# Graph network of four layers: the operands of long VectorE passes in two stages, and GpSimd's memsets in two others

**Profile.** How to read it: one execution, slowest core, us unless ns; L and a number is a source line. 1 busy time by engine, 2 the same in 40 slices (tenths; PEclk the granted TensorE clock), 3 DMA queues, 4 the chain that set the end, 5 groups by cost and what they waited for, 6 DMA issues and landing times. The chain is left out here.

```text
span 6706.0 us, 72784 instructions
## 1 busy us (share of the span) xinstructions
PE 4800.0 (72%) x18455; PEld 2650.4 (40%) x18455; DVE 4429.9 (66%) x7915; ACT 2411.4 (36%) x6652; POOL 3729.1 (56%) x3983
## 2 busy tenths in 40 slices
PE   0111478855699999969997888556577878787876
PEld 0100355534344455446664444222233334444443
DVE  4100488755688888789996666466566767666666
ACT  0100477755433333335553333222222224333333
POOL 1777200045366666400005888788787757777777
PEclk9555698877899999989996555555578777777666
DMA  9000133334344444379994333344455552222221
GB/s 349 21 7 13 61 109 107 113 103 117 93 83 83 83 86 86 71 198 286 282 288 105 82 83 82 85 110 108 105 139 146 146 123 62 65 65 64 63 62 42
DMA packets 845867, 733.47 MB, mean 109 GB/s; under 512 B 545388, under 2 KB 552514, under 8 KB 845328
## 3 DMA queue, kind: packets, MB, share of 16 engines
q1 hardware_dynamic: 543408, 519.54, 27.5%
q0 software_dynamic: 102464, 90.84, 8.4%
q10 hardware_dynamic: 199584, 118.45, 5.8%
HBM read 455.90 MB, written 276.55 MB: 109 GB/s over the span
## 5 line engine op out<-in xcount | busy, mean ns | idle before, releaser
L1367 POOL DMA_INDIRECT df_hs<-u,keep_idx x396 | 514.3, 1299 | 828.5 <-POOLq L243 708.1
L806 POOL DMA_INDIRECT den_xd<-t,keep_gather x224 | 231.5, 1034 | 796.0 <-DMA xd<-den_xd 728.2
L884 POOL DMA_INDIRECT sc_xg<-t,keep_gather x396 | 448.1, 1132 | 389.6 <-DVE sc_h L196 210.7
L1367 POOL DMA_INDIRECT hd_gat<-u,keep_idx x396 | 473.9, 1197 | 163.1 <-issue 117.6
L1900 POOL DMA_INDIRECT out_x<-hd_x,keep_scat_out x396 | 460.5, 1163 | 150.2 <-issue 119.6
L798 POOL DMA_INDIRECT t<-keep_ptr_pay,keep_scat_ptr x396 | 397.7, 1004 | 256.3 <-issue 130.5
L1367 POOL DMA_INDIRECT ml_gat<-u,keep_idx x396 | 404.6, 1022 | 149.8 <-issue 68.0
L1367 POOL DMA_INDIRECT pr_gat<-sd,keep_idxsd x396 | 414.2, 1046 | 110.4 <-issue 69.8
L724 PE MATMUL den_ps_dt<-keep_consts,den_dh 128*128 128x128 f32 x792 | 143.8, 311 | 427.3 <-ACT den_dh L682 297.7
L756 PE MATMUL den_ps_dhid<-den_dh2t,keep_weights 64*128 64x512 f32 x396 | 162.2, 907 | 396.1 <-issue 371.9
L1356 PE MATMUL at_ps_m<-at_vx,keep_msg_twice 128*128 128x512 f32 x792 | 364.5, 603 | 23.3 <-DVE at_vx L1247 23.3
(11 more groups left out here) (314 smaller groups left out, 13150.0 us busy)
## 6 DMA issues: line engine op xcount, KB each, us to landing
u<-den_dh SPq DMA_DIRECT2D x198, 256.0 KB
t<-tab_row ACTq DMA_DIRECT2D x99, 272.0 KB, 11.2
tab_x<-in_x SPq DMA_DIRECT2D x99, 256.0 KB
den_dx<-in_x SPq DMA_DIRECT2D x99, 256.0 KB
out_x<-den_dx SPq DMA_DIRECT2D x99, 256.0 KB
sc_et<-in_etype_row SPq DMA_DIRECT2D x99, 256.0 KB
at_v<-vt SPq DMA_DIRECT2D x198, 128.0 KB
at_et<-in_etype_row SPq DMA_DIRECT2D x99, 256.0 KB
```

The costliest lines, as they stand in the source:

```text
L806: pool.indirect_dma_start(xd[i][:, u, :], None, e.T0, bass.IndirectOffsetOnAxis(ap=e.gather0[:, b, TU + u:TU + u + 1], axis=0), bounds_che ...
L884: pool.indirect_dma_start(xg[i][:, u, :], None, e.T0, bass.IndirectOffsetOnAxis(ap=e.gather0[:, b.n, u:u + 1], axis=0), bounds_check=NP - ...
L1367: pool.indirect_dma_start(gat[i][:, u, :], None, table, bass.IndirectOffsetOnAxis(ap=idx_all[:, c:c + 1], axis=0), bounds_check=rows - 1, ...
```

**Timings so far.**

- time, median of 3 runs: 6690.26 us (6682.97 to 6697.36)
- profiled execution, its own time: 6707.86 us
- span of the profiled execution: 6706.0 us
- busy over the span: PE 72%, DVE 66%, POOL 56%, ACT 36%
- granted TensorE clock, mean: 0.756

**Task.**

```python
def _layernorm(x, eps=1e-05):            # over the last axis
    return (x - mean(x)) / jnp.sqrt(var(x) + eps)

def L1(h, proj_cosim, W_ffn, b_ffn, src, dst):
    h_src, h_dst = h[src], h[dst]
    scale = jnp.linalg.norm(h_src) * jnp.linalg.norm(h_dst) + 1e-06
    cosim = jax.nn.relu((h_src * h_dst / scale) @ proj_cosim)
    gate = jnp.exp(jnp.clip(cosim.sum(-1, keepdims=True), -5.0, 5.0))
    src_diff = segment_sum(h_src - h_dst, dst)
    h_diff = segment_sum(src_diff[src] * gate, dst)
    return jax.nn.relu(h_diff @ W_ffn.T + b_ffn)

def L2(x, src, dst, W0, b0, W1, b1):
    return jax.nn.relu((x + segment_sum(x[src], dst)) @ W0 + b0) @ W1 + b1

def L3(f, Wq, bq, Wk, bk, Wv, bv, Wo, bo, Wf, bf, gamma, beta, src, dst):
    q, k, v = ((f @ W + b).reshape(n, 4, 16) for W, b in ((Wq, bq), (Wk, bk), (Wv, bv)))
    score = jnp.exp(jnp.clip(jnp.sum(k[src] * q[dst], -1) / 8.0, -5.0, 5.0))
    wv = segment_sum(v[src] * score[..., None], dst) / (segment_sum(score, dst)[..., None] + 1.0)
    h = f @ Wf + bf + wv.reshape(n, 64) @ Wo + bo
    return h + (_layernorm(h) * gamma + beta)

# x: 100000 x 64 f32; 50000 edges src -> dst, sorted by dst
x = x + L0(relu(_layernorm(x)), ...)     # typed attention, not touched by the diff
x = x + L1(relu(_layernorm(x)), ...)     # difference and propagate
x = x + L2(relu(_layernorm(x)), ...)     # mlp
x = x + L3(relu(_layernorm(x)), ...)     # heads
```

**Modification.**

- `difference`: the difference and the values of each segment's last edge are written to PSUM (`ps_t` in place, `ps_l`), and both scans read them there; the product comes first in the step. The projection is made edge-major: four products with the edges as the stationary side replace one over 512 columns, and ScalarE's Relu accumulates the sum over the features, four instructions a group, in place of a Relu, four products with ones and a copy.
- `heads`: the weights, the reciprocals and the scaled rows stay in PSUM (`ps_s`, `ps_r`, `ps_h`). The mask that the first scan reads comes into PSUM by a bf16 product (`ps_same`). Q is written beside the turned rows in `ps_t`, K and V come from one product. `ps_h` has two buffers instead of three.
- `propagate` and `mlp`: GpSimd no longer sets a tile to zero that nothing reads, after each gather.
- Small copies that prepare the new weights and the mask's rows are added ahead of these stages.

```diff
...
-        e.bq8 = keep.sb("bq8", [P, 1])
+        e.bq8, e.bk_up = keep.sb("bq8", [P, 1]), keep.sb("bk_up", [P, 1])
+        e.wq_twice, e.w_vk = keep.sb("wq_twice", [P, P]), keep.sb("w_vk", [P, P])
+        e.ident_bf, e.next_rows = keep.sb("ident_bf", [P, P], BF16), keep.sb("next_rows", [P, GE], BF16)
...
-                link(v.tensor_scalar(e.bq8[:, :], e.W["bq"], 1.0 / 8.0, None, ALU.mult))
+                for half in range(2):
+                    up = slice(half * D, (half + 1) * D)
+                    link(v.tensor_scalar(e.bq8[up, :], e.W["bq"][0:D, :], 1.0 / 8.0, None, ALU.mult))
+                    link(v.tensor_copy(e.bk_up[up, :], e.W["bk"][0:D, :]))
+                    link(v.tensor_copy(e.wq_twice[0:D, up], e.W["wq"][0:D, :]))
+                    link(v.tensor_copy(e.w_vk[0:D, up], e.W["wk" if half else "wv"][0:D, :]))
+                link(v.tensor_copy(e.ident_bf[:, :], e.C["ident"]))
...
+                sp.dma_start(next_f[:, :], e.same_next.rearrange("(g x) -> g x", x=GE)).then_inc(rows_in, 16)
...
+                link(v.tensor_copy(e.next_rows[0:NG, :], next_f[:, :]))
...
-def gather(pool, table, idx_all, gat, gathered, st, pos, rows, rest=None, rested=None):
+def gather(pool, table, idx_all, gat, gathered, st, pos, rows):
 
     i = st.s
     for u in range(TU):
...
         pool.indirect_dma_start(gat[i][:, u, :], None, table,
                                 bass.IndirectOffsetOnAxis(ap=idx_all[:, c:c + 1], axis=0),
                                 bounds_check=rows - 1, oob_is_err=False).then_inc(gathered[i], 16)
-        if rest is not None:
-            wait(pool, rested, st.n * TU + u)
-            pool.memset(rest[:, :], 0.0).then_inc(rested, 1)
...
-        ps_p, ps_c, ps_b = s.ps("p", [D, GE]), s.ps("c", [P, TU]), s.ps("b", [P, TU, D])
+        ps_p, ps_l, ps_b = s.ps("p", [P, TU, D]), s.ps("l", [D, GE]), s.ps("b", [P, TU, D])
...
                         v.wait_ge(turned, b.n + 1)
-                        wait(v, b_ready, b.n - (U - 1))
-                        v.tensor_tensor(diff[:, :], ps_t[b.s][:, :], hb[b.s][:, :], ALU.subtract).then_inc(diff_done, 1)
+                        v.wait_ge(hb_done, b.n + 1)
+                        wait(v, p_ready, b.n - (U - 1))
+                        v.tensor_tensor(prod[b.s][:, :], ps_t[b.s][:, :], hb[b.s][:, :], ALU.mult).then_inc(prod_done, 1)
                     if st.on():
                         i = st.s
                         v.wait_ge(hd_in[i], 16 * (st.k + 1))
                         v.wait_ge(same_in[i], 16 * (st.k + 1))
-
-                        v.scalar_tensor_tensor(out=lastv[:, :], in0=same[i][:, :], scalar=-1.0, in1=hd[i][:, :],
+                        wait(v, hb_done, st.n)
+
+                        v.scalar_tensor_tensor(out=ps_l[:, :], in0=same[i][:, :], scalar=-1.0, in1=hd[i][:, :],
                                                op0=ALU.add, op1=ALU.mult).then_inc(last_done, 1)
                     if b.on():
+                        v.wait_ge(prod_done, b.n + 1)
+                        v.tensor_tensor(ps_t[b.s][:, :], ps_t[b.s][:, :], hb[b.s][:, :], ALU.subtract).then_inc(diff_done, 1)
+                    if st.on():
+                        v.wait_ge(last_done, st.n + 1)
+                        wait(v, sq2, st.n - (U - 1))
+                        v.tensor_tensor_scan(hb[i][:, ::-1], same[i][:, ::-1], ps_l[:, ::-1],
+                                             0.0 if st.first() else hb[(i - 1) % U][:, 0:1],
+                                             ALU.mult, ALU.subtract).then_inc(hb_done, 1)
+                    if b.on():
                         v.wait_ge(diff_done, b.n + 1)
-                        v.tensor_tensor_scan(sd[b.s][:, ::-1], same[b.s][:, ::-1], diff[:, ::-1],
+                        wait(v, sd_done, b.n)
+                        wait(v, b_ready, b.n - (U - 1))
+                        v.tensor_tensor_scan(sd[b.s][:, ::-1], same[b.s][:, ::-1], ps_t[b.s][:, ::-1],
                                              0.0 if b.first() else sd[(b.s - 1) % U][:, 0:1],
                                              ALU.mult, ALU.add).then_inc(sd_done, 1)
-                    if st.on():
-                        v.wait_ge(last_done, st.n + 1)
-                        wait(v, sq2, st.n - (U - 1))
-                        v.tensor_tensor_scan(hb[i][:, ::-1], same[i][:, ::-1], lastv[:, ::-1],
-                                             0.0 if st.first() else hb[(i - 1) % U][:, 0:1],
-                                             ALU.mult, ALU.subtract).then_inc(hb_done, 1)
-                    if b.on():
-                        v.tensor_tensor(prod[b.s][:, :], ps_t[b.s][:, :], hb[b.s][:, :], ALU.mult).then_inc(prod_done, 1)
-                    if st.on():
-                        v.wait_ge(hb_done, st.n + 1)
-                    if b.on():
-                        v.wait_ge(sd_done, b.n + 1)
...
-                        a.wait_ge(c_ready, b.n + 1)
-                        a.copy(e.gate[:, bass.ds(pos(b) * TU, TU)], ps_c[:, :]).then_inc(c_kept, 1)
+                        a.wait_ge(p_ready, b.n + 1)
+                        wait(a, c_kept, b.n)
+                        for u in range(TU):
+                            c = pos(b) * TU + u
+                            m = a.activation(junk_p[:, u, :], ps_p[:, u, :], ACT.Relu, accum_out=e.gate[:, c:c + 1])
+                        m.then_inc(c_kept, 1)
...
-                        wait(pe, relu_done, b.n, e.pe_passed)
-                        pe.matmul(ps_p[:, :], e.W["proj"][0:D, :], prod[b.s][:, :], start=True, stop=True).then_inc(p_ready, 1)
+                        wait(pe, c_kept, b.n, e.pe_passed)
+                        for u in range(TU):
+                            m = pe.matmul(ps_p[:, u, :], prod[b.s][:, u * P:(u + 1) * P], e.W["proj"][0:D, :],
+                                          start=(u == 0), stop=(u == TU - 1), skip_group_check=True)
+                        m.then_inc(p_ready, 1)
...
-                        wait(pe, prod_done, st.n - (U - 1), e.pe_passed)
+                        wait(pe, sd_done, st.n - (U - 1), e.pe_passed)
...
-                    if b.on():
-                        wait(pe, relu_done, b.n + 1, e.pe_passed)
-                        wait(pe, c_kept, b.n, e.pe_passed)
-                        for u in range(TU):
-                            m = pe.matmul(ps_c[:, u:u + 1], act[:, u * P:(u + 1) * P], e.C["ones"][0:D, 0:1],
-                                          start=(u == 0), stop=(u == TU - 1), skip_group_check=True)
-                        m.then_inc(c_ready, 1)
...
-                    gather(pool, e.SD, e.idxsd, gat, gathered, st, st.n, EP, rest, rested)
+                    gather(pool, e.SD, e.idxsd, gat, gathered, st, st.n, EP)
...
-                    gather(pool, e.U2, e.idx2, gat, gathered, st, st.n, EP + NP, rest, rested)
+                    gather(pool, e.U2, e.idx2, gat, gathered, st, st.n, EP + NP)
...
-        ps_t, ps_q, ps_k, ps_v, ps_s = s.ps("t", [D, GE]), s.ps("q", [D, GE]), s.ps("k", [D, GE]), s.ps("v", [D, GE]), s.ps("s", [P, GE])
-        ps_h = [s.ps(f"h{i}", [P, TU, 2 * D]) for i in range(U)]
+        ps_t, ps_vk, ps_r, ps_same = [s.ps(n, [P, GE]) for n in ("t", "vk", "r", "same")]
+        ps_s = [s.ps(f"s{i}", [P, GE]) for i in range(2)]
+        ps_h = [s.ps(f"h{i}", [P, TU, 2 * D]) for i in range(2)]
...
+                        sw = ps_s[c.n % 2]
...
-                        v.tensor_tensor(wz[i][0:D, :], vt[i][:, :], wz[i][0:D, :], ALU.mult).then_inc(wz_done, 1)
-                    if b.on():
-                        v.wait_ge(k_ready, b.n + 1)
+                        v.tensor_tensor(sw[0:D, :], vt[i][:, :], sw[0:D, :], ALU.mult).then_inc(wz_done, 1)
+                    if b.on():
+                        v.wait_ge(vk_ready, b.n + 1)
...
-                        v.scalar_tensor_tensor(out=prod[:, :], in0=ps_k[:, :], scalar=e.W["bk"][0:D, :], in1=qt[b.s][:, :],
+                        v.scalar_tensor_tensor(out=prod[:, :], in0=ps_vk[D:P, :], scalar=e.bk_up[D:P, :], in1=qt[b.s][D:P, :],
...
+                        v.wait_ge(same_in[i], 16 * (c.k + 1))
...
-                        v.tensor_tensor_scan(wv[i][:, ::-1], same[i][:, ::-1], wz[i][:, ::-1],
+                        v.tensor_tensor_scan(wv[i][:, ::-1], same[i][:, ::-1], sw[:, ::-1],
...
-                        v.wait_ge(same_in[j], 16 * (st.k + 1))
+                        v.wait_ge(same_ready, st.n + 1)
...
-                        v.tensor_tensor_scan(xb[j][:, ::-1], same[j][:, ::-1], xl[j][:, ::-1],
+                        v.tensor_tensor_scan(xb[j][:, ::-1], ps_same[:, ::-1], xl[j][:, ::-1],
...
-                        v.tensor_scalar(clip[:, :], ps_s[:, :], 5.0, -5.0, ALU.min, ALU.max).then_inc(clip_done, 1)
-                    if g.on():
+                        v.tensor_scalar(clip[:, :], ps_s[b.n % 2][:, :], 5.0, -5.0, ALU.min, ALU.max).then_inc(clip_done, 1)
+                    if g.on():
```

(78 more changed lines are left out.)

24 lines of the change are left out of this document (7 added, 17 removed).

**After the run.** Change in run time: +1.8%.

The changed kernel takes 6796.43 us (median of 8 runs, 6764.66 to 6820.81) beside 6680.88 us for the kernel before (8 runs, 6663.47 to 6697.36). The ratio is 1.0177, 95% interval 1.0151 to 1.0203: slower by 1.8%, where 6410 us was forecast. The profiled execution took 6791.24 us.

The account below looks back on a forecast made before the run. GpSimd was taken to bound the four stages; savings of 95 (difference), 95 (heads), 50 (propagate) and 40 us (mlp) sum to 280 us. That gave 6410 us, 8 times in 10 between 6310 and 6530 us.

Parts of the forecast that it names:

- the saved K product: In heads, the product saved was said to ease the TensorE and VectorE loop that the mask's product joins; no separate size.
- The prediction's reading of GpSimd: An indirect DMA starting beside a scan over two SBUF operands takes 2.00 us, the next 1.00: the scan blocks GpSimd's memory access.
- The step that failed: From GpSimd's shorter instructions to stage time: 95 us less in difference, 95 in heads, 50 in propagate, 40 in mlp.
- Difference, forecast -95 us: Four gathers at 1.05 us plus 0.30 us make 5.4 us a group instead of 6.41, over 99 groups.
- Heads, forecast -95 us: Eight GpSimd instructions need 10.6 us instead of 11.86, at most 125 us; 95 counted because of the TensorE and VectorE loop.
- Propagate and mlp, forecast -50 and -40 us: Dropping the memset gains about 0.15 us per gather, 60 us a stage at most; less counted for VectorE waits and busy TensorE.
- The contrary case of the prediction: Heads' loop lengthens to 13.5 us a group (+160 us), gathers without memset hit VectorE's passes: about 6750 us; slower 0.05.

**Why the prediction was wrong.**

**The main cause.** 280 us less were forecast, and the kernel took 116 us more. Heads became 1.11 us a step (one group's share of the stage) slower, 11.86 to 12.97 us, 109 us in all, where 95 us less were forecast; with heads alone put back to its old form the kernel took 6701.01 us, 1.002 of the kernel before (1.0003 to 1.0038) in place of 1.0177. The main part of it is that TensorE's results reached their readers late while GpSimd, now with shorter instructions, ran its indirect DMAs: ScalarE's copy of the transposed rows came more than 2 us behind the recorded start of the transposes in 36 of 88 steps, 195 us in all, where it had been 4 steps and 12 us. With heads' output stores left out no copy was later than 1.1 us, and the step was 10.58 us.

The 1.11 us have two parts, measured by leaving heads' output stores out of both kernels, one run each. Without stores the step is 10.25 us in the kernel before and 10.58 us in the changed one: 0.33 us is a longer loop of TensorE, VectorE and ScalarE. The stores then add 1.61 us before and 2.39 us after: the other 0.78 us. The second part is good to about 0.25 us: the same changed heads took 12.72 us a step in the trace of another kernel, which differs in propagate and mlp alone.

**The longer loop** fits the mask's product. The first scan of heads now waits for it, and it stands behind the eight output products in TensorE's order. With the mask read from SBUF and the product left out the step was 12.49 us, 0.23 to 0.48 us less than in the two traces of the changed heads, but the intervals of the ratios overlap (1.0111 to 1.0182 against 1.0151 to 1.0203), so this part is not shown. The prediction named this product as one thing that "joins" the loop, and counted it against the saved K product. The other merges, Q beside the turned rows and K and V in one product, with VectorE's operands left in SBUF, took 6704.49 us, 1.0016 of the kernel before (0.9989 to 1.0042), with a step of 11.87 us. There GpSimd's own 11.55 us nearly fill the step, and the copy was over 2 us late in 14 of 88 steps, 49 us in all; what the merges do beside a faster GpSimd was not tried.

**The dearer stores.** Before the change GpSimd set heads' step: eight indirect DMAs with their issue made 11.84 of 11.86 us, and in the middle of heads it waited for nobody. After it they make 10.41 us, and GpSimd waits for the rows that it stores. The stores then start 0.8 us behind the rows (median; 2.4 us before), and GpSimd mostly runs four stores and four gathers, or twice as many, in one block beside TensorE's output products and transposes. With the stores kept but fed from a constant buffer, so that they need not wait, the step was 12.12 us, 11.90 without one interval of 33.9 us; with the wait kept and the stores gone it was 10.60 us. So neither the wait alone (0.02 us) nor GpSimd's own length is the cost: the stores beside TensorE's work are (1.3 to 1.5 us), and more so when their start is tied to the finished rows (2.1 to 2.4 us). The plainest case is the one interval of 33.9 us: GpSimd issued 24 stores in a row with nothing to wait for, and the copy started 29.8 us behind the recorded transposes.

What holds TensorE's results back stays open. It is not the operands in PSUM by themselves, which are all there in the run without stores. The gathers that the transposes read had been issued 5 us before them in one of the worst steps, and a memset between all the DMA instructions, which breaks their close row, gave a step of 12.61 us, hardly less than the 12.72 and 12.97 us without it. The granted clock of heads was 0.71 of full before and after, so the clock is not it. The length of GpSimd's unbroken row goes with it in part: rows of 4 DMAs without the stores gave at most 1.1 us, rows of mostly 8 and 16 up to 8.9 us, the row of 24 gave 29.8 us; but before the change GpSimd's row in heads was unbroken too, with longer DMAs, and only 4 copies were late. Whether it is GpSimd's instructions or the transfers that they start was not separated.

By TensorE's records alone one can't say whether the engine stood still or its signal came late: the Trainium skill, Perfetto Trace Analysis, section "Tensor Engine Instruction (MATMUL, LD_WEIGHTS)", has the start of such a record as the start of the prefetch and its end as computed. The rows agree so far, as in that step the recorded start lies 8.3 us ahead of the copy that needed it. The readers tell more. In 11 of the 36 late steps VectorE's clip, which reads the score product that TensorE makes after the transposes, started 0.04 us behind the late copy, where 1.05 to 1.13 us lie between them in most steps of the run without stores. There TensorE had finished both, and the signal was late.

**Step by step.** The prediction's reading of GpSimd was right: a gather that meets a scan with two SBUF operands took 2.00 us and the next 1.00 us, and with one operand in PSUM the means fell from 1299 to 1063 ns in difference and from 1197 and 1163 to 1015 and 988 ns in heads. (The Trainium skill, GPSIMD Engine Reference, section "1. Specifications", says that GpSimd shares its SBUF interfaces with VectorE and contends with instructions that have two SBUF inputs; the trace agrees, with these numbers.) It expected 10.6 us of GpSimd a step in heads and got 10.41. The step that failed came next: it passed the time that GpSimd was freed of on to the stage. It did so only in part, or not at all:

- Difference, forecast -95 us: -31 us. GpSimd's sum fell to 4 x (1.063 + 0.30) = 5.45 us, as forecast, but the step only to 6.07 (from 6.39). Direction right, size wrong by a factor of three. Here too TensorE's results now come late: VectorE, idle, got the turned rows more than 2 us behind the recorded transposes in 37 of 88 steps, up to 8.6 us; before the change in none. No run changes this stage alone.
- Heads, forecast -95 us: +109 us. Even without any stores the loop takes 10.58 us, so at most 1.28 us a step (125 us) was to be had, and the stores took 2.39 back.
- Propagate and mlp, forecast -50 and -40 us: +21 and +24 us. The small GpSimd memset behind each gather, which the change takes out, was taken for 0.15 us of cost a gather. It stands mostly in the issue time: 1.38 us from gather to gather with it, 1.30 without. And taking it away made the steps longer: 6.03 to 6.24 and 6.36 to 6.61 us. With the memsets alone put back the steps were 6.03 and 6.35 again, and the kernel took 6759.09 us, 1.0115 of the kernel before (1.0085 to 1.0146) in place of 1.0177. In propagate VectorE's idle time before a sum over TensorE's result went from 153 to 233 us over the stage, and with the memsets back to 172 us; that this is the same effect as in heads is argued from the likeness and not shown. In mlp the granted clock moved too, from 0.81 to 0.78, and it was 0.82 with the memsets back; TensorE's busy time a step rose from 5.05 to 5.26 us. Whether the clock lengthened that step or followed from it is not shown.

The contrary case of the prediction, a loop of heads of 13.5 us and 6750 us in all, had the right stage and nearly the size (12.97 us), but gave it to a longer loop, which was 10.58 us without the stores, and to gathers running into VectorE's passes, where they got shorter; that its number came near is luck. Slower as a whole was given a chance of 0.05.

**What to carry to other kernels.**

When one engine's time just fills a stage, taking time from it gives at most what the loop of the others leaves free, and what that is can be measured ahead: leave out the engine's removable work (here the stores) and look at the step. Then ask what the freed engine will be released by, and beside whose work its instructions will now run; here the stores moved from the end of a full queue to just behind the rows they store. And look at how long after a product's record its reader starts: the loss showed there, and in no engine's busy time. A small instruction that seems to do nothing, in a queue of DMA instructions, is to be tried out alone before it is taken away.

**What was not expected of the hardware.**

- In heads the results of TensorE's transposes reached ScalarE up to 8.9 us behind their recorded start while GpSimd issued indirect DMAs: 195 us in 88 steps with eight such DMAs a step, 2 us with four. Beside 24 of them in a row it was 29.8 us. In propagate and difference, with gathers alone, the readers came up to 15.6 and 8.6 us late.
- A 128x128 memset of 0.22 us between two indirect DMAs on GpSimd lengthened their distance by 0.08 us only, 1.30 to 1.38, since the idle time before the DMA fell from 0.30 to 0.17 us.
